# Second phase of a gated block by pairs of tiles, with the up-projection computed transposed

### What does this kernel compute?

```python
def ffn(hidden_states, gate_w, up_w, down_w, fc1_w, fc2_w, expert_w, ln_gamma, ln_beta):
    # gate_w 1024x8, up_w 1024x2048, down_w 2048x1024, fc1_w 1024x512, expert_w 512x512, fc2_w 512x1024
    logits = jnp.einsum('bsh,he->bse', hidden_states, gate_w)
    routing_weights, _ = jax.lax.top_k(logits, 2)
    h = jax.nn.relu(jnp.einsum('bsh,hi->bsi', hidden_states, up_w)) ** 2
    shared_out = jnp.einsum('bsi,ih->bsh', h, down_w)
    x_latent = jnp.einsum('bsh,hl->bsl', hidden_states, fc1_w)
    expert_out = jnp.einsum('bsl,lm->bsm', x_latent, expert_w)
    moe_out = expert_out * jnp.sum(routing_weights, axis=-1, keepdims=True)
    routed_out = jnp.einsum('bsl,lh->bsh', moe_out, fc2_w)
    return layernorm(shared_out + routed_out, ln_gamma, ln_beta)
x = x + jnp.tanh(g_xattn[0]) * xattn0(ctx, ctx, layernorm(x))
x = x + jnp.tanh(g_ffn[0]) * ffn0(layernorm(x))
x = x + jnp.tanh(g_xattn[1]) * xattn1(layernorm(x), ctx)      # this x is called x3 in the kernel
x = x + jnp.tanh(g_ffn[1]) * ffn(layernorm(x))                # the second phase
```

### Which lines change?

The second phase takes two tiles together, eight pairs in all, with no hardware loop. `first` now holds a 128x128 block of the up weights stationary and streams the transposed rows of both tiles, 256 columns, so its result is already transposed: 96 matmuls of 256 columns for a chunk of a pair stand for 48 of 512. The turning over of the hidden activations and the copy back are gone. `second` is unchanged in shape, 24 matmuls of 512 columns for a tile and chunk. The rows are transposed in float32, before the split in high and low, and the split is made from the PSUM bank. The router's weight has to multiply columns now: it is put on a diagonal, multiplied with a matrix of ones on TensorE, copied by ScalarE, and multiplied in by VectorE. There are four staging buffers in place of five, with a new order of weights. The residual is loaded a second time into a buffer of its own, and the end of a tile (`finish`) uses fused operations on halves.

Lines taken out are shown for the buffers only; the functions they belong to stand above.

```diff
+            NG, PAIR, NC = T // 2, 2 * P, INT // HALF + 1
...
-            xTs = [sb(f"xT{p}", [P, 2 * D], BF16) for p in range(2)]
-            xnf = sb("xnf", [P, D])
-            xh = [sb(f"xh{n}", [P, D], BF16) for n in range(2)]
-            xT = [[t[:, D * n:D * n + D].rearrange("p (k m) -> p k m", k=KD) for n in range(2)] for t in xTs]
-            rl, hf = sb("rl", [P, HALF]), sb("hf", [P, HALF])
-            hs = [sb(f"hs{n}", [P, HALF], BF16) for n in range(2)]
-            hT = [sb(f"hT{n}", [P, 2, 4, P], BF16) for n in range(2)]
+            res = [x3o, sb("res1", [P, D])]
+            xT = [sb(f"xT_{n}", [P, KD, PAIR], BF16) for n in ("hi", "lo")]
+            h32 = [sb(f"h32_{n}", [P, HALF]) for n in range(2)]
+            hT = [sb(f"hT{n}", [P, 2, 4, PAIR], BF16) for n in range(2)]
+            ones, diag, rwb = sb("ones", [P, P]), sb("diag", [P, 2, P]), sb("rwb", [P, PAIR])
             st3, st4 = sb("st3", [P, 16]), sb("st4", [P, 16])
-            lg, rw = sb("lg", [P, 8]), sb("rw", [P, 1])
-            xbank = psum("xbank", [P, D], BF16)
-            tb = psum("tb", [P, 2, D], BF16)
+            lg, rw = sb("lg", [P, 2, 8]), sb("rw", [P, 2])
+            xbank = psum("xbank", [P, HALF])
             ub = psum("ub", [P, 2, HALF])
-            yb = psum("yb", [P, D])
+            yb = psum("yb", [P, 2, D])
             lb = psum("lb", [P, HALF])
...
+            groups = {"router": group(of_rows(router_w), rtw, 0, KD, slice(0, NE), KD)}
+            for n in range(CH):
+                groups[f"up{n + 1}"] = group(of_rows(up_w), upw, 0, KD, slice(HALF * n, HALF * n + HALF), D // HALF)
+                if n == 0:
+                    groups["product"] = group(of_rows(product_dram), exw, 0, KL, wide, 1)
+                else:
+                    groups[f"down{n}"] = group(of_rows(down_w), dnw, 4 * (n - 1), 4, wide, 1)
+            groups[f"down{CH}"] = group(of_rows(down_w), dnw, 4 * (CH - 1), 4, wide, 1)
+
+            BEFORE = ("router", "up1", "product")
+            BETWEEN = {0: ("up2",), 1: ("down1", "up3"), 2: ("down2", "up4"), 3: ("down3", "down4"), 4: ()}
+            stages = [gamma[:], beta[:], res[1][:], x3o[:]]
+            NS = len(stages)
...
+                sp.dma_start(x3[1][:], x3_dram[1]).then_inc(S["x_in1"], 16)
+                for q in pieces:
+                    if q is first_of_last:
+                        next_rows(0)
+                    if q is first_in_x3o:
+                        sp.wait_ge(x3_stored, 16 * T)
+                    if q["group"] == "product":
+                        sp.wait_ge(product_stored, 16 * KL)
+                    stage_free(q["slot"], q["after"])
+                    sp.dma_start(q["view"], q["src"]).then_inc(w_in[q["slot"]], 16)
+                for slot, (g, v) in enumerate(((gamma, ln_gamma), (beta, ln_beta))):
+                    stage_free(slot, last_of[slot])
+                    sp.dma_start(g[:], row(v)).then_inc(gb_in, 16)
+                for slot in (2, 3):
+                    stage_free(slot, last_of[slot])
+                for g in range(NG):
...
+                def rows_high(g, n):
+
+                    r, half_ = n // 2, n % 2
+                    act.wait_ge(S["xT_done"], 4 * g + n + 1)
+                    if g:
+                        act.wait_ge(S["first_done"], 2 * NC * g)
+                    act.activation(xT[0][:, 4 * half_:4 * half_ + 4, P * r:P * r + P],
+                                   xbank[:].rearrange("p (k m) -> p k m", k=4), ACT.Copy).then_inc(S["xT_hi"], 1)
+
+                def high(n, b):
+
+                    if positive(n - 1):
+                        act.wait_ge(S["second_done"], 2 * (n - 1))
+                    act.activation(hT[n % 2][:, 0, 2 * b:2 * b + 2, :].rearrange("p k m -> p (k m)"), h32[b][:],
+                                   ACT.Copy).then_inc(S["hid_hi"], 1)
+
+                for n in range(4):
+                    rows_high(0, n)
+                for g in range(NG):
+                    if g == 0:
+                        split(BEFORE)
+                    act.wait_ge(S["rwb_done"], g + 1)
+                    if g:
+                        act.wait_ge(S["scaled"], 2 * g)
+                    act.activation(rwb[:], lb[:, PAIR:2 * PAIR], ACT.Copy).then_inc(S["rwb_copied"], 1)
                     for ch in range(NC):
+                        n = g * NC + ch
+                        for b in range(2):
+                            if ch == 0:
+                                act.wait_ge(S["scaled"], 2 * g + b + 1)
+                            else:
+                                m = 2 * (g * CH + ch - 1) + b + 1
+                                act.wait_ge(S["first_done"], 2 * n + b + 1)
+                                act.wait_ge(S["hid_lo"], 2 * (n - 1) + b + 1)
+                                act.activation(h32[b][:], ub[:, b, :], ACT.Relu).then_inc(S["relu_done"], 1)
+                                act.wait_ge(S["relu_done"], m)
+                                act.activation(h32[b][:], h32[b][:], ACT.Square).then_inc(S["square_done"], 1)
+                                act.wait_ge(S["square_done"], m)
+                            high(n, b)
+                        if g == 0:
                             split(BETWEEN[ch])
+                    if g + 1 < NG:
+                        for n in range(4):
+                            rows_high(g + 1, n)
...
+                def rows_low(g, n):
+
+                    r, half_ = n // 2, n % 2
+                    view = (slice(None), slice(4 * half_, 4 * half_ + 4), slice(P * r, P * r + P))
+                    dve.wait_ge(S["xT_hi"], 4 * g + n + 1)
+                    dve.tensor_tensor(xT[1][view], xbank[:].rearrange("p (k m) -> p k m", k=4), xT[0][view],
+                                      ALU.subtract).then_inc(S["xT_lo"], 1)
+
+                def low(n, b):
+
+                    dve.wait_ge(S["hid_hi"], 2 * n + b + 1)
+                    half_ = hT[n % 2][:, :, 2 * b:2 * b + 2, :].rearrange("p a k m -> p a (k m)")
+                    dve.tensor_tensor(half_[:, 1, :], h32[b][:], half_[:, 0, :], ALU.subtract).then_inc(S["hid_lo"], 1)
+
+                def weigh(g):
+
+                    o_r.tile(g)
+                    dve.wait_ge(S["logits_done"], g + 1)
                     carry(dve, dspare[:], half[:])
+                    for r in range(2):
+                        dve.max(lg[:, r, :], lb[:, NE * r:NE * r + NE]).then_inc(o_r.sem, o_r.up())
                     dve.wait_ge(o_r.sem, o_r.count())
+                    dve.tensor_tensor(rw[:].unsqueeze(2), lg[:, :, 0:1], lg[:, :, 1:2], ALU.add) \
+                        .then_inc(S["weight_ready"], 1)
+                    dve.wait_ge(S["weight_ready"], g + 1)
+                    if g:
+                        dve.wait_ge(S["rwb_done"], g)
+                    for r in range(2):
+                        dve.tensor_scalar(diag[:, r, :], ident[:], rw[:, r:r + 1], None, ALU.mult) \
+                            .then_inc(S["diag_ready"], 1)
+
+                def finish(g, r):
+
+                    t = 2 * g + r
+                    dve.wait_ge(S["second_done"], 2 * (g * NC + NC - 1) + r + 1)
+                    moments(yb[:, r, :], st4, oy, t, "y_var")
+                    if t == 0:
+                        dve.wait_ge(gb_ready, 2)
+                    dve.wait_ge(S[f"res_in{r}"], 16 * (g + 1))
+                    dve.tensor_tensor(res[r][:], res[r][:], beta[:], ALU.add).then_inc(oy.sem, oy.up())
+                    if t:
+                        dve.wait_ge(S["out_ready"], 2 * t)
+                    for h in range(2):
+                        dve.scalar_tensor_tensor(h32[h][:], yb[:, r, HALF * h:HALF * h + HALF], st4[:, 12:13],
+                                                 gamma[:, HALF * h:HALF * h + HALF], ALU.subtract, ALU.mult) \
+                            .then_inc(S["y_read"], 1)
+                    dve.wait_ge(S["y_rstd"], t + 1)
+                    dve.wait_ge(S["y_read"], 2 * (t + 1))
+                    dve.wait_ge(oy.sem, oy.count())
+                    for h in range(2):
+                        cols = slice(HALF * h, HALF * h + HALF)
+                        dve.scalar_tensor_tensor(res[r][:, cols], h32[h][:], st4[:, 15:16], res[r][:, cols],
+                                                 ALU.mult, ALU.add).then_inc(S["out_ready"], 1)
+
+                for r in range(2):
+                    normalise(0, r)
+                for n in range(4):
+                    rows_low(0, n)
+                for g in range(NG):
+                    if g == 0:
+                        split(BEFORE[0:1])
+                    else:
+                        finish(g - 1, 0)
+                    weigh(g)
+                    if g == 0:
+                        split(BEFORE[1:])
+                    else:
+                        finish(g - 1, 1)
                     for ch in range(NC):
+                        n = g * NC + ch
```

(253 more changed lines are left out.)

150 lines of the change are left out of this document (19 added, 131 removed).

### What does the profiler show before the change?

How to read it: one execution, slowest core, us unless ns; L and a number is a source line. 1 busy time by engine, 2 the same in 40 slices (tenths; PEclk the granted TensorE clock), 3 DMA queues, 4 the chain that set the end, 5 groups by cost and what they waited for, 6 DMA issues and landing times.

```text
span 1710.3 us, 31730 instructions
## 1 busy us (share of the span) xinstructions
PE 1523.0 (89%) x12113; PEld 761.4 (45%) x12240; DVE 919.2 (54%) x1868; ACT 780.5 (46%) x1743; POOL 430.5 (25%) x523
## 2 busy tenths in 40 slices
PE   6568888887888888886899999999999999999997
PEld 3334444343434443333344444444444444444443
DVE  2368888787878888676653333322333233333332
ACT  1448888787878887775621121112111121112110
POOL 1165555555555555332210000000000000000000
PEclk9889999999999999897999999999999999999999
DMA  9211111111111100205810000000000000000000
GB/s 350 83 53 39 51 51 51 51 51 51 51 51 51 50 26 27 87 26 186 282 51 25 1 25 25 25 7 18 25 25 25 0 25 25 25 0 25 25 13 13
DMA packets 30553, 88.32 MB, mean 52 GB/s; under 512 B 4592, under 2 KB 5360, under 8 KB 30448
## 3 DMA queue, kind: packets, MB, share of 16 engines
q1 hardware_dynamic: 22672, 65.12, 10.9%
q10 hardware_dynamic: 7776, 21.70, 3.3%
HBM read 67.93 MB, written 18.87 MB: 51 GB/s over the span
## 4 chain that ended last, share of the span: by engine, by line
PE 47%; issue 4%; DVE 1%; DMA 1%; ACT 1%; POOL 0%; POOLq 0%; ACTq 0%; DVEq 0%
PE yb L1284 22%; PE ub L1257 22%; PE tb L1269 2%; PE xbank L1232 1%; PE lb L1296 0%; DMA x_tiles<-in_up_w 0%; DMA inv_up_or_beta<-in_up_w 0%; DMA xT<-in_up_w 0%; DVE up_lo L1156 0%; DVE expert_lo L1156 0%; DVE xT L1143 0%; DVE st L1116 0%; DVE down_lo L1156 0%; ACT up_hi L1068 0%; DVE rw L1171 0%
## 5 line engine op out<-in xcount | busy, mean ns | idle before, releaser
L473 ACT ACTIVATE vbd<-tbank 32x128 f32<-32x128 f32 x1024 | 274.0, 268 | 63.0 <-PE tbank L778 40.1
L1257 PE MATMUL ub<-up_hi,xT 128*128 128x512 bf16 x1008 | 238.9, 380 | 4.3 <-issue 3.5
L1284 PE MATMUL yb<-down_hi,hT 128*128 128x512 bf16 x1006 | 236.6, 380 | 5.5 <-issue 4.7
L1149 DVE COPY hT<-tb 128x1024 bf16<-128x1024 bf16 x80 | 55.3, 691 | 288.5 <-PE tb L1269 288.5
L373 POOL TENSOR_SCALAR kz<-kp,headmask 128x528 f32<-128x528 f32 (+1 forms) x256 | 193.9, 777 | 0.0
L1088 ACT ACTIVATE rl<-ub 128x512 f32<-128x512 f32 x64 | 38.1, 596 | 301.5 <-PE ub L1257 301.5
L1049 POOL TENSOR_TENSOR st<-st,neg_half 128x1 f32<-128x1 f32 x16 | 23.4, 1460 | 586.9 <-DVE st L1121 586.9
L1083 ACT ACTIVATE hf<-ub,rw 128x512 f32<-128x512 f32 x16 | 11.0, 687 | 339.5 <-DVE rw L1171 339.5
L1257 PEld LDWEIGHTS ub<-up_hi,xT 128*128 128x128 bf16 x1024 | 98.8, 98 | 117.7 <-issue 4.6
L1284 PEld LDWEIGHTS yb<-down_hi,hT 128*128 128x128 bf16 x1024 | 98.1, 98 | 114.5 <-issue 5.3
L1257 PE MATMUL ub<-up_lo,xT 128*128 128x512 bf16 x512 | 122.2, 382 | 0.0
(11 more groups left out here) (206 smaller groups left out, 2516.2 us busy)
## 6 DMA issues: line engine op xcount, KB each, us to landing
x_tiles<-in_x SPq DMA_DIRECT2D x16, 512.0 KB, 4.4
ctxa<-in_ctx SPq DMA_DIRECT2D x16, 512.0 KB, 5.3
ctxc<-in_ctx SPq DMA_DIRECT2D x16, 512.0 KB, 3.5
x_scratch<-x3o ACTq DMA_DIRECT2D x16, 512.0 KB, 2.8
x_tiles<-x_scratch SPq DMA_DIRECT2D x16, 512.0 KB, 3.3
out<-x_tiles ACTq DMA_DIRECT2D x16, 512.0 KB, 2.7
fc<-in_fc_w SPq DMA_DIRECT2D x1, 2048.0 KB, 15.2
stage<-in_gate_t SPq DMA_DIRECT2D x1, 2048.0 KB, 24.0
```

Source lines behind the costliest of these rows:

```text
L473: act.activation(vbd[j % 2][k][r, u, :, 0:HD], vwin[r, P * k:P * k + P].rearrange("p (h d) -> p h d", d=HD), ACT.Copy).then_inc(S["vbd_rea ...
L1149: dve.tensor_copy(hT[q][:].rearrange("p a k n -> p (a k n)"), tb[:, q, :]).then_inc(S["hT_copied"], 1)
L1257: ins = pe.matmul(ub[:, (ch + p) % 2, :], xT[p][xa][:, k, :], w[wa][:, k, c0:c0 + HALF], start=(q == 0 and k == 0), stop=(q == 2 and k == ...
L1284: ins = pe.matmul(yb[:, HALF * h:HALF * h + HALF], hT[(ch + p) % 2][:, xa, k, :], w[wa][:, k0 + k, HALF * h:HALF * h + HALF], start=(ch == ...
```

### How long did it take before?

| | value |
|---|---|
| device time, median of 3 runs | 1716.29 us (1711.96 to 1717.08) |
| profiled execution, span | 1710.3 us |
| PE busy, whole span | 1523.0 us (89%) |
| DVE, ACT, POOL busy | 919.2, 780.5, 430.5 us |
| 920 to 1000 us: PE busy, DVE, ACT | 79.48, 30.80, 14.83 us; granted clock 1.00 |
| 1100 to 1300 us: PE busy, DVE, ACT | 198.78, 65.32, 37.87 us; granted clock 1.00 |
| 760 to 800 us: PE busy, DVE, ACT | 22.66, 27.61, 23.58 us; granted clock 0.70 |
| 830 to 860 us: PE busy, DVE, ACT | 22.86, 18.80, 17.85 us; granted clock 0.89 |

### Faster or slower?

Run time went down by 1.6%.

| | before | after |
|---|---|---|
| device time, median | 1716.68 us (1711.96 to 1718.9, 4 runs) | 1688.26 us (1687.15 to 1689.41, 4 runs) |
| ratio | | 0.9839, 95% interval 0.9821 to 0.9858 |
| profiled execution, span | 1710.3 us | 1685.5 us |

The kernel is 28.4 us (1.6%) faster.

A forecast was written before the change was run, and what follows sets the result against it. TensorE was taken to bound the second phase. Gains of 4 us in seven pairs, 5 in the first pair and 0.5 at the end, against 2 us for a slower clock, gave 1709 us, range 1697 to 1727.

The forecast's parts named there:

- a steady pair: Each of the seven pairs after the first: its terms sum to 0.5 us less a pair, 4 us in seven.
- the first pair: Pair 0: weight waits mostly hidden under twice the work, start delayed some 10 us, router's copy held back; 5 us gain.
- the end: The end of the kernel: a gain of 0.5 us.
- That a 256-column matmul costs half of a 512-column one: Products of `first`: weight loads hide behind 256 columns; 240 more starts at 2 ns cost 0.5 us a pair.
- The price of a float32 transpose: Transposes of the rows, sixteen a pair: about 0.22 us each, 3.5 us, from two records in 0.44 us.
- The new wait: After `first` of chunk 0 in each pair: spreading matmuls 0.3 us, then PE waits about 1.4 us for ScalarE and VectorE.
- The clock after the new waits: PE behind the new waits: if some slow it as a 2.37 us wait did, 2 us are lost.
- its worst case: Strongest way to slower: 256-column matmuls add 15 us, clock falling after every new wait 10 us; 1734 us; slower 0.23.

### Why was the prediction wrong?

The direction and the account of what moves were right; the time fell below the range, mainly since two terms were too small: a steady pair was to gain 0.5 us and gained 2.1, and the first pair was to gain 5 us and gained 11.7. Besides, 2 us were set aside for a lower clock that did not come, and the end gained 2.3 us, not 0.5.

**The main cause of the measured 28.4 us.** Two things made the kernel faster, both of them time of TensorE, which is busy in 99% of a steady pair. First, the turning over of the hidden activations is gone: its ten groups of transposes took 4.4 us of a pair. What takes its place costs 2.4 us: 0.6 for the narrower matmuls and 1.8 for the way of the router's weight, which now has to be spread over columns. The transposes of the rows cost as much as before, 1.75 us. So two tiles took 2 x 55.53 us and a pair takes 108.98 us, 2.1 less, which is 14.6 us in the seven pairs behind the first. With 35 of the 40 hidden transposes of a tile left out of the old kernel, its tile took 53.58 us and the kernel 30.9 us less, so the time lay in the transposes themselves. Second, in tile 0 TensorE had to wait for the stream of weights, and the work of a pair covers that stream: the first two tiles, from their first product on, took 130.5 us and now take 110.9. When the old kernel did the products of tile 0 twice, 51.8 us of added work cost 36.2 us only, and the waits inside the tile vanished: the cover was worth 14.8 us there. Of the 19.6 us another 2.1 are the steady gain of a pair. Of the last 2.7, 1.7 can be two waits of the old kernel behind the last product of tile 0 (0.94 and 0.79 us, for VectorE's copies of the transposed rows of tile 1); in the changed kernel these transposes stand between products, without a wait. The rest was not isolated, and no run tested this part. From these 19.6 us a later start takes 7.9 us back, and the end gives 2.3.

**That a 256-column matmul costs half of a 512-column one: right.** It was taken from transposes, whose loads hide behind 128 columns. Measured: 109.2 ns against 215.8 ns, so the doubled number of matmuls and weight loads costs 0.6 us a pair; 0.5 was expected. The busy time of weight loads rose from 761.4 to 923.5 us, and the only idle time in front of these matmuls is that for the router's weight. The Trainium skill, page "TensorE: Matmul & The Clock Gate", section "Back-to-back issue gap", puts the isolated gap at N/2.4 + 2.5 ns at full clock, 216 ns for 512 columns, 109 for 256 and 56 for 128; the trace agrees at all three (215.8, 109.2, 56). The same section's sustained figures, 131 ns for 512 and 81 for 128, are not what these traces show, and the measurement decides.

**The price of a float32 transpose: the step that failed in the steady pair.** The prediction took 0.22 us for each, from a line that showed two of them in 0.44 us. That busy time contains the modelled tail of the last matmul, about 0.2 us, which the same prediction had taken off the group of eight bf16 transposes (0.61 us of busy time, 0.44 us of advance). Taken off here too, the same line would have given some 0.12 us each. By distances between starts four take 0.44 us, 0.11 us each, and sixteen 1.75 us, not 3.5. With these transposes issued twice in the changed kernel, a pair took 1.74 us longer. These 1.75 us are the whole difference of 1.6 us a pair between forecast and measurement (the other terms miss by 0.15 us the other way), 12 us in seven pairs.

**The new wait: right.** The spread (the two matmuls that turn the router's weights on their diagonal into rows) and the wait for ScalarE and VectorE behind it were to cost 0.3 and 1.4 us a pair, together 1.7, and took 1.82 by the distance of starts, 0.45 and 1.37. With the spread moved between the halves of chunk 0 a pair took 107.60 us. So the changed kernel still had 1.38 us a pair on its path that a move of one call removes.

**The clock after the new waits: it did not fall.** The prediction set 2 us aside, and its worst case 10, because eight matmuls had taken 3.12 us after a wait of 2.37 us. Behind the waits of 1.20 us the eight matmuls of 256 columns took 1.05 us, as everywhere, and the granted clock of a steady pair is 1.00. Waits of 1.2 us were not followed by the slower matmuls that came behind the wait of 2.37 us.

**The first pair: the mechanism right, the size wrong.** The prediction saw 24 us of excess in tile 0, a start delayed by some 10 us, and took 5 us as the gain, also because ScalarE's splits would hold back the copy of the router's weight. Measured: the start came 7.9 us later (two normalisations, and four groups of transposes through one bank, where PE waits 6.6 us for VectorE). The router's copy was not held back: the wait before chunk 1 of pair 0 is 1.29 us, as in later pairs. And behind the first product no wait for weights was left at all, where the prediction had allowed for some. What PE waited for from the last matmuls of the first phase to the end of pair 0, in the changed kernel:

```profile
PE xbank L1243 <- DVE x_tiles L1129: 6.8, 1, 6.8
PE xbank L1243 <- DVE xT_lo L1137: 6.6, 3, 3.6
PE lb L1263 <- DVE router_lo L1111: 1.5, 1, 1.5
PE ub L1292 <- DVE h L1209: 1.3, 1, 1.3
```

That the stream itself became faster is excluded by the traces. Its last split, on GpSimd, in the kernel before and in the changed one:

```profile
857.22 2.13 POOL L1043 TENSOR_TENSOR down_lo<-inv_gate_or_gamma,down_hi 128x1024 bf16<-128x1024 f32 x1 [5.25 <-ACT down_hi L1068]
```

```profile
885.74 2.13 POOL L1039 TENSOR_TENSOR down_lo<-inv_gate_or_gamma,down_hi 128x1024 bf16<-128x1024 f32 x1 [5.52 <-ACT down_hi L1055]
```

Before, this split ended 66 us after the first product (793.54), longer than the 55.5 us that a tile's work takes; after, it ends 83 us after the first product (805.22), and a pair's work takes 109. The stream's length is not fixed: the splits of later chunks stand behind the activations of earlier ones in the programs of ScalarE and VectorE, and with the products of tile 0 done twice in the old kernel the same split ended 85 us after the first product.

**The hardware loop and the end.** Unrolling gave nothing that can be seen: the tiles of the old kernel take 55.53 us each in the loop, and tile 1, ahead of the loop, 55.68. The end gained about 1 us by a shorter chain (from the last matmul's end to the store's issue 7.3 us before, 6.3 after); the other part of the 2.3 us is that the last pair has no transposes and router matmuls of a next one, which take some 3.0 us in a pair and 1.7 in a tile.

### What carries over to other kernels?

Price a matmul or transpose by the distance between starts, never by the busy time of its row, and divide by the instructions in the source: the tail of 0.2 us doubled the price of a group of two here. When weights stream in during the first unit of work, compare how long the stream lasts with how long the unit's own work does; here a unit of twice the rows hid a stream that one did not, though the stream grew longer with it. Operand order decides whether a result comes out transposed, and halving the columns of a matmul to get it was almost free here, 0.6 us in 109.

### What did the runs show of the hardware that was not expected?

A float32 transpose of 128x128 takes one record and 0.11 us of PE, twice a bf16 one (0.056 us), while an ordinary float32 matmul of 128 columns (the spread) shows two records and takes 0.22 us (0.45 us for two). A matmul of 128x8 bf16 with its own weight load takes 0.025 us (eight in 0.20 us). Also, a wait of 1.2 us in every pair left the granted clock at 1.00.
